# Residual sum of x and attention on GpSimd: accumulating DMA replaced by a tensor add

## The edit

The transfer that adds x_tok into t1 is removed. In its place GpSimd adds the two tiles with one tensor_tensor instruction, which stands ahead of the wait for `quarters_added` instead of behind it. The semaphore `carried_ready` then counts by 1 instead of by 16 at each place that waits for it, and the one-element add into `paced` is made only when a group s-6 exists.

```diff
@@ turn_x (VectorE)
-                wait_for(dve, carried_ready, g - UNROLL, 16)
+                wait_for(dve, carried_ready, g - UNROLL)
@@ step (VectorE)
-                    wait_for(dve, carried_ready, s - 3, 16)
+                    wait_for(dve, carried_ready, s - 3)
@@ step (GpSimd)
                     else:
-                        wait_for(pool, carried_ready, s - 3, 16)
+                        wait_for(pool, carried_ready, s - 3)
+                if live(s - 2):
+                    slot = (q - 2) % UNROLL
+                    pool.tensor_tensor(t1[:, slot], t1[:, slot], x_tok[:, slot], ALU.add).then_inc(carried_ready, 1)
                 if not direct(s - 6):
                     wait_for(pool, quarters_added, s - 6, 16)
-                if live(s - 2) or live(s - 6):
+                if live(s - 6):
                     pool.tensor_tensor(paced[:, 1, q:q + 1], minus_half[:, 0, 0:1], minus_half[:, 0, 0:1], ALU.add)
-                if live(s - 2):
-                    slot = (q - 2) % UNROLL
-                    add_tokens(t1[:, slot].rearrange("p t c -> p (t c)"), x_tok[:, slot].rearrange("p t c -> p (t c)"), carried_ready)
                 if live(s - 6) and not direct(s - 6):
                     add_halves((q - 6) % UNROLL, 1, experts_added)
```

## The program it belongs to

```python
t = _ln(t, ln0_g, ln0_b)
y1 = _ln(t, ln1_g, ln1_b)
t = t + einsum('btc,oc->bto', sigmoid(y1) * y1, W_out)      # attention sum
y2 = _ln(t, ln2_g, ln2_b)
wht = einsum('btc,oc->bto', y2, W_whiten)
t = t + sigmoid(wht @ W_recep.T) * (square(relu(wht @ W_key.T)) @ W_value.T)
...
x = x + _L0_conv_ref(_ln_c(x), ...)                         # x is added to t
t = t + _L0_ffn_ref(_ln_t(t), ...)                          # experts
```

## The kernel as it stood

| | before |
|---|---|
| median of 3 runs | 2049.61 us (2049.29 to 2052.06) |
| profiled execution: its time / its span | 2052.11 us / 2050.3 us |
| TensorE matmul busy | 2023.1 us (99%) |
| VectorE busy | 1910.1 us (93%) |
| ScalarE busy | 1841.3 us (90%) |
| GpSimd busy | 1120.7 us (55%) |
| chain that ended last: TensorE / DMA | 94% / 3% |
| granted TensorE clock, mean | 0.996 |
| transfers `t<-x_tok` (L958) | x128, 256.0 KB each, 5.9 us to landing |

### Profiler output for the unedited kernel

One profiled execution on the slowest core, in us unless ns is written; L12 is line 12 of the kernel. 1 busy time (PEld: TensorE's weight loads), 2 busy tenths in 40 slices (PEclk: granted clock), 3 DMA queues, 4 the chain that ended last, 5 costly groups with the idle time before them and its releaser, 6 DMA issues.

```text
span 2050.3 us, 49316 instructions
## 1 busy us (share of the span) xinstructions
PE 2023.1 (99%) x13464; PEld 1764.7 (86%) x13464; DVE 1910.1 (93%) x6170; ACT 1841.3 (90%) x4484; POOL 1120.7 (55%) x1553
## 2 busy tenths in 40 slices
PE   7999999999999999999999999999999999999998
PEld 6888888888888888888888888888888888888887
DVE  6899999999999999999999999999999999999977
ACT  4899999999999999999999999999999999999885
POOL 2355555555555556555555555555555555555553
PEclk9999999999999999999999999999999999999999
DMA  3499999999999999999999999999999999999987
GB/s 75 88 180 189 189 180 188 187 183 185 189 185 182 188 187 180 191 187 182 184 188 187 180 190 185 181 187 189 184 184 188 187 180 191 184 184 186 186 160 137
DMA packets 240792, 365.83 MB, mean 178 GB/s; under 512 B 27251, under 2 KB 159603, under 8 KB 224756
## 3 DMA queue, kind: packets, MB, share of 16 engines
q0 software_dynamic: 90864, 296.79, 75.9%
q1 hardware_dynamic: 146736, 67.24, 14.7%
q10 hardware_dynamic: 3156, 1.39, 0.3%
HBM read 35.01 MB, written 33.55 MB: 33 GB/s over the span
## 4 chain that ended last, share of the span: by engine, by line
PE 94%; DMA 3%; ACT 1%; issue 1%; POOL 1%; DVE 1%; SPq 0%; DVEq 0%; POOLq 0%; ACTq 0%
PE psum L443 21%; PE psum L374 17%; PE psum L373 17%; PE psum L372 17%; PE psum L408 9%; PE psum L510 6%; PE psum L525 5%; DMA weighted<-weighted 2%; PE psum L465 2%; PE psum L380 1%; ACT z L568 0%; POOL rstd L1000 0%; DMA ident<-in_identity 0%; ACT weighted L667 0%; DVE weighted L903 0%
## 5 line engine op out<-in xcount | busy, mean ns | idle before, releaser
L903 DVE TENSOR_TENSOR weighted<-psum,gates 128x1024 f32<-128x1024 f32 x384 | 465.1, 1212 | 42.5 <-PE psum L374 30.6
L443 PE MATMUL psum<-wvalue,squared 128*128 128x128 f32 x4096 | 500.9, 276 | 1.3 <-ACT squared L634 1.3
L443 PEld LDWEIGHTS psum<-wvalue,squared 128*128 128x128 f32 x4096 | 479.3, 192 | 1.5 <-ACT squared L634 1.5
L568 ACT ACTIVATE z<-t,shift,rstd 128x128 f32<-128x128 f32 x1024 | 424.3, 507 | 16.0 <-POOL shift L1003 12.8
L372 PE MATMUL psum<-exp_hi,z_hi 128*128 128x512 f32 x1024 | 414.7, 405 | 1.0 <-DVE weighted L903 1.0
L954 POOL DMA_DIRECT2D weighted<-weighted x377 | 405.9, 1077 | 4.5 <-issue 4.4
L374 PE MATMUL psum<-exp_hi,z_lo 128*128 128x512 f32 x1024 | 404.9, 395 | 0.0
L373 PE MATMUL psum<-exp_lo,z_hi 128*128 128x512 f32 x1024 | 403.7, 394 | 0.0
L1000 POOL TENSOR_TENSOR rstd<-var_eps,minus_half 128x12 f32<-128x12 f32 (+1 forms) x129 | 290.1, 2249 | 160.0 <-DVE var_eps L757 160.0
L629 ACT ACTIVATE relu<-psum 128x512 f32<-128x512 f32 x512 | 304.4, 595 | 19.2 <-PE psum L374 7.3
L634 ACT ACTIVATE squared<-relu 128x512 f32<-128x512 f32 x512 | 308.3, 631 | 0.0
(11 more groups left out here) (99 smaller groups left out, 3724.1 us busy)
## 6 DMA issues: line engine op xcount, KB each, us to landing
weighted<-weighted POOLq DMA_DIRECT2D x125, 1024.0 KB, 8.8
weighted<-weighted POOLq DMA_DIRECT2D x126, 512.0 KB, 6.1
x_in<-in_x SPq DMA_DIRECT2D x512, 64.0 KB, 3.2
t<-x_tok POOLq DMA_DIRECT2D x128, 256.0 KB, 5.9
weighted<-weighted POOLq DMA_DIRECT2D x126, 256.0 KB, 6.6
weighted<-x POOLq DMA_DIRECT2D x126, 256.0 KB, 3.8
out<-y_out SPq DMA_DIRECT2D x504, 64.0 KB, 1.7
raw_exp<-in_expert_w ACTq DMA_DIRECT2D x1, 512.0 KB
```

The source lines that it names most:

```text
L443: last = pe.matmul(value[:, t * C:(t + 1) * C], squared[:, j, t * P:(t + 1) * P], wvalue[:, j, :], start=(j == 0), stop=(j == HB - 1))
L568: last = act.activation(dst[:, t, :], src[:, t, :], ACT.Identity, bias=shift[:, row, t:t + 1], scale=rstd[:, row, t:t + 1])
L903: dve.tensor_tensor(weighted[:, q, :, t * C:(t + 1) * C], expert_pairs[t % PAIRS].rearrange("p (e c) -> p e c", e=E), gates[:, t, :].unsqu ...
```

## A guess before measuring

The prediction took TensorE to bound the kernel. A 1.0 us add less 0.46 us slack left 0.54 us a step: 128 x 0.54 = 69 us, and 2049.6 + 69 is about 2118 us; it forecast 2114 us, range 2048 to 2140.

## On the chip

Run time went up by 9.1%.

The kernel became slower: 2237.28 us (median of 6 runs, 2236.21 to 2238.27) against 2050.29 us before (6 runs). The ratio is 1.0913, with a 95% interval of 1.0901 to 1.0925. The added time is 187 us, which over 128 steps is 1.46 us a step. The granted clock was 0.996 before and after, so it has no part in it.

What follows compares the result with a forecast made beforehand.

Steps and rivals of the forecast that it cites:

- TensorE bounds the kernel, so the saved transfer buys nothing: Matmuls are busy 99% of the span without gaps in steady steps; savings on GpSimd or DMA queues buy nothing by themselves.
- The two engines exclude each other for instructions with two SBUF inputs, and GpSimd gets in between two pieces: GpSimd's add gets in between two of L793's four pieces on VectorE; the rest of L793 waits until the add ends.
- The add starts when the transfer is issued, in the middle of L793: GpSimd's add would start at about 1008.9, when its transfer is issued, while VectorE runs the four pieces of L793.
- The add takes 1.0 us, and VectorE loses as much: Add at one to two times VectorE's 0.69 us, 0.7 to 1.4, say 1.0; L818 ends at 1012.2 instead of 1011.17.
- The slack is 0.46 us, from L818 to the first matmul that needs it: L818 ended at 1011.17, matmul L372 started at 1011.63; beyond this slack, 0.54 us of each step becomes TensorE's wait.
- The way to no loss that the prediction named: GpSimd gets in only behind L793, at 1009.97, beside L818 and neighbours reading PSUM; time stays 2049 us (within 0.2%: chance 0.28).

## Afterwards

### Why the prediction was wrong in size

**The main cause.** GpSimd's add of two 128x512 tiles starts while VectorE runs L768 (x_tok minus the mean, times g0), whose two tensor inputs both lie in SBUF. VectorE then stands still until the add is over: one piece of L768 takes 2.15 us instead of 0.34. About 0.34 us of the 1.80 us lost in a step is slack; the other 1.46 us reaches TensorE in each of 128 steps, 187 us in all. When the add was made to wait until VectorE had gone on to instructions that read PSUM, the kernel took 2049.03 us, as before the change (ratio 0.9994, 0.9984 to 1.0003). When the old kernel kept its transfer and got an unused add at that place, it took 2239.33 us (one run). So the collision is shown as the cause, and not the missing transfer or the order. That the second input in SBUF makes VectorE stand still fits every row: in the changed kernel's last steps, where VectorE runs only instructions with one input in PSUM beside the add, these keep their 0.69 and 0.68 us. It was not shown apart from the size of the instructions.

The prediction's points:

- *TensorE bounds the kernel, so the saved transfer buys nothing.* Right. The kernel without transfer and without collision took 2049.03 us, against 2050.39 before.
- *The two engines exclude each other for instructions with two SBUF inputs, and GpSimd gets in between two pieces.* Right in kind. It had been read from a one-element add that took 0.62 us beside such an instruction and 0.22 us elsewhere. The Trainium skill, SBUF — State Buffer, section Who interferes with whom, says that the second of two SBUF inputs reaches VectorE through a read interface shared with GpSimd's reads. The Trainium skill, SBUF — State Buffer, section Summary: rules for kernel authors, says that the one that issues second is blocked fully until the first is done. The trace agrees that the piece waits out the whole add (2.15 us instead of 0.34); as to who comes first, the piece that waited is recorded as begun 0.42 us ahead of the add (1013.21 against 1013.63), so recorded starts don't tell the winner.
- *The add starts when the transfer is issued, in the middle of L793.* A small miss. It started 0.60 us after the issue began (1013.03 to 1013.63), before that record ended, and struck the third of the four pieces of L768 instead. The trace before had such a start: its next two issues begin 0.58 us apart (1012.68 and 1013.26), though the first is recorded with 0.87 us. Both lines have two SBUF inputs and both lie ahead of the instructions that TensorE waits for (z_lo, L803 and L818), so the price should be much the same; no run had the add beside L793.
- *The add takes 1.0 us, and VectorE loses as much.* This is the step that failed. The value was a guess between one and two times VectorE's 0.69 us, and the upper end was 1.4. The add took 1.57 us, and VectorE lost 1.80 us in a step, because its standing still is 0.23 us longer than the add's record. Woken out of a wait the add took 1.27 us; the other 0.30 us come with its place directly behind the issue of a transfer, as it took 1.58 us there without any collision too. The prediction's range did not even cover its own terms: with 1.4 us its sum comes to 2049.6 + 128 x (1.4 - 0.46), or 2170 us, above the range's end of 2140; and its forecast of 2114 lies 4 us under its own sum of 2118. The Trainium skill, GPSIMD Engine Reference, section 3.1 Elementwise — side-by-side cycle accounting, gives 4497 ns for such an add of 2048 elements; a quarter of it, 1.12 us, is an estimate from it for 512 elements, and nearer to the 1.27 us measured.
- *The slack is 0.46 us, from L818 to the first matmul that needs it.* Somewhat too large. Another dependence ran out sooner: the transpose of the logits, L835, ended 0.42 us ahead of the second block of matmuls (L372), which waits for it (1011.99 and 1012.41 in the trace before), and after the change that block starts 0.06 us behind the transpose's end (1018.81 and 1018.87), so 0.36 us is of use. The place where TensorE now waits first and longest is another one, its transposes L408 behind L803, for 1.23 us a step. VectorE's loss less the lengthening of the step gives 0.30 to 0.34 us in the changed kernel, in the old one with the unused add and in the one with half of the add.

With 1.80 us lost and the 0.36 us of slack read from the traces, the prediction's kind of sum gives 128 x (1.80 - 0.36) = 184 us, near the measured 187, where the prediction had 69 us. The term for what VectorE loses moved it most: 0.80 of the 0.92 us by which the loss of each step differs from the forecast. The way to no loss that the prediction named, an add beside the instructions that read PSUM, didn't come about by itself; it took one wait to bring it about.

### What to carry to other kernels

An elementwise add handed to an idle GpSimd was free here while VectorE ran instructions with one input in SBUF, and cost 187 us beside those with two: look up what VectorE executes in that stretch, and try holding the add back with a wait until it is past those with two. Price such a collision with the whole length of GpSimd's instruction and a little more (1.80 us for a record of 1.57), from a measured length. Look for it in the lengths of VectorE's instructions, as a stalled VectorE appears there and not as idle time. And with TensorE 99% busy, taking a transfer off the DMA queues gained nothing (2049.03 against 2050.39 us).

### What the runs showed of the hardware

- GpSimd's add isn't proportional to its size: 0.73 us for 256 elements and 1.27 us for 512 when it was woken out of a wait, so halving the elements saved 0.54 us and not half.
- Directly behind the issue of a transfer the add's record is longer by 0.30 us: 1.02 us for 256 elements and 1.57 us for 512, and 0.51 us instead of 0.21 for four. It is so with and without a collision (1.57 us beside L768, 1.58 us beside L803 and L818), and the add's record begins before that of the issue has ended.
- VectorE stood still 0.23 us longer than the add's record, and from before its recorded start: the piece that was held begins at 1013.21 and would have ended at 1013.55, and the add's record begins at 1013.63.
- A short add did not hold VectorE up. With an add of four elements at the same place L768 kept its 345 ns; adds of 256 and 512 elements held it for 1.25 and 1.80 us a step. Why the short one doesn't was not tried and stays open.
